# A batch's work laid over its slots anew, all steps written out, and the causal mask of the bank scores added by TensorE

**Profile.** The page is one execution under the profiler, slowest core; times in us unless marked ns, Lnnn a source line. Parts: engine busy times, 40 slices in busy tenths (PEclk is TensorE's granted clock), DMA queues, the critical chain, the costliest instruction groups (busy, mean ns, idle before and its releaser), DMA issues.

```text
span 666.4 us, 17040 instructions
## 1 busy us (share of the span) xinstructions
PE 519.3 (78%) x4293; PEld 342.8 (51%) x4326; DVE 448.7 (67%) x1402; ACT 379.7 (57%) x915; POOL 366.1 (55%) x577
## 2 busy tenths in 40 slices
PE   2168999998798798898797997511599999999930
PEld 0034445454454354354353552211589999989930
DVE  4357767878679579678577783436267777767726
ACT  4316776876776676777676767420255555555520
POOL 7113444754875875865765848574144545454544
PEclk9999999999999899999899998755599999999985
DMA  2434334243243243343376402732222222222228
GB/s 78 107 98 115 102 106 120 89 117 103 87 127 98 82 125 95 105 118 84 100 219 164 128 3 66 246 133 80 50 56 66 59 60 67 59 60 60 60 90 288
DMA packets 61937, 67.79 MB, mean 102 GB/s; under 512 B 8402, under 2 KB 52245, under 8 KB 59456
## 3 DMA queue, kind: packets, MB, share of 16 engines
q1 hardware_dynamic: 56128, 58.22, 31.5%
q0 software_dynamic: 4608, 8.47, 4.0%
q10 hardware_dynamic: 1152, 0.53, 0.3%
HBM read 44.63 MB, written 21.12 MB: 99 GB/s over the span
## 4 chain that ended last, share of the span: by engine, by line
PE 41%; issue 15%; DVE 13%; DMA 13%; POOL 11%; ACT 4%; SPq 1%; POOLq 1%; DVEq 1%; ACTq 0%
DMA result_rows<-yg,ydest 9%; PE pO L843 8%; PE pU L873 7%; PE pS L859 6%; PE pU L991 4%; PE pS L1001 4%; PE pM L831 3%; PE pU L877 3%; POOL pr L595 3%; POOL routed_rows L642 2%; PE pM L921 2%; POOL rstd L607 2%; ACT yg L789 1%; DMA ks<-k_parts 1%; PE pM L946 1%
## 5 line engine op out<-in xcount | busy, mean ns | idle before, releaser
L699 ACT ACTIVATE pr<-pS 128x512 f32<-128x512 f32 (+1 forms) x352 | 188.3, 559 | 81.1 <-PE pS L859 73.4
L873 PE MATMUL pU<-ks,qs 96*128 96x512 bf16 (+3 forms) x512 | 115.9, 307 | 24.2 <-DMA ks<-k_parts 17.5
L655 POOL DMA_INDIRECT result_rows<-yg,ydest x80 | 79.2, 990 | 96.0 <-ACT yg L789 81.1
L843 PE MATMUL pO<-pr,va 128*9 128x512 f32 (+3 forms) x1024 | 94.6, 442 | 26.2 <-POOL pr L595 21.7
L595 POOL TENSOR_SCALAR_AFFINE_SELECT pr<-pr 128x512 f32<-128x512 f32 x128 | 81.2, 638 | 58.5 <-ACT pr L699 56.6
L1062 DVE TENSOR_REDUCE nmax<-pU 128x2 f32<-128x1024 f32 x64 | 78.4, 1225 | 50.1 <-PE pU L877 48.0
L859 PE MATMUL pS<-qs,ks 128*128 128x256 bf16 (+3 forms) x480 | 107.5, 298 | 5.1 <-ACT pr L699 4.2
L642 POOL DMA_INDIRECT routed_rows<-rows,dest x64 | 65.6, 1025 | 53.6 <-DVE res_row L1180 33.8
L1001 PE MATMUL pS<-qs,xnT 128*128 x640 | 87.2, 280 | 0.2 <-issue 0.2
L873 PEld LDWEIGHTS pU<-ks,qs 96*128 96x128 bf16 x512 | 45.5, 99 | 80.5 <-issue 29.9
L877 PE MATMUL pU<-maskneg,identb 128*128 128x256 bf16 (+1 forms) x320 | 82.1, 257 | 0.0
(11 more groups left out here) (168 smaller groups left out, 852.4 us busy)
## 6 DMA issues: line engine op xcount, KB each, us to landing
ks<-k_parts SPq DMA_DIRECT2D x48, 192.0 KB
qs<-q_parts SPq DMA_DIRECT2D x16, 384.0 KB
xg<-routed_rows SPq DMA_DIRECT2D x80, 65.0 KB, 1.9
w1s<-L_ffn_W SPq DMA_DIRECT2D x4, 1024.0 KB, 6.5
ks<-result_rows SPq DMA_DIRECT2D x8, 512.0 KB, 6.7
q_parts<-parts SPq DMA_DIRECT2D x16, 192.0 KB
k_parts<-parts SPq DMA_DIRECT2D x16, 192.0 KB, 2.7
qs<-q_parts SPq DMA_DIRECT2D x16, 192.0 KB
```

The lines of the kernel that those rows point to most:

```text
L655: pool.indirect_dma_start(results[:, :], bass.IndirectOffsetOnAxis(ap=ydest[q][:, 0:1], axis=0), yg[q % 2][:, :], None, bounds_check=2 * B ...
L699: act.activation(prob_of[kb][:, h:h + nh, :], pS[:, (g + i) % 2, 0:nh * QN[kb]].rearrange("p (h q) -> p h q", h=nh), ACT.Exp, scale=SCALE) ...
L843: last = pe.matmul(pO[32 * h:32 * h + HD + 1, kb * P:T], va[pvp][:, kb, G * gm + h, :], prob_of[kb][:, h, :], start=(kb == 0), stop=(kb == ...
L873: pe.matmul(dst, qs[0:MROW, p1, h, qt * P:(qt + 1) * P], ks[0:MROW, p1, h, 0:(qt + 1) * P], start=start, stop=False, skip_group_check=True)
```

**Starting point.**

| what | us |
| --- | --- |
| median of 3 runs | 671.26 |
| lowest, highest | 667.61, 677.35 |
| the profiled execution's own time | 668.21 |
| its span | 666.4 |
| PE busy | 519.3 (78%) |
| DVE busy | 448.7 (67%) |
| ACT busy | 379.7 (57%) |
| POOL (GpSimd) busy | 366.1 (55%) |
| PE busy in 84:140 (written-out batches 0 and 1) | 53.17 of 56 |
| PE busy in 194:248 (looped batches) | 47.47 of 54 |
| issue, share of the chain in 128:177 and in 227:276 (looped) | 20.2%, 20.6% |
| issue, share of the chain in 325:374 (mostly written out) | 5.9% |
| casts of Q's product in looped batches, further starts | 227.11, 275.65 |

**Computes.**

```python
def _layernorm(x, axis=-1, eps=1e-05): ...

x = L0_attn_target                                   # (8, 512, 128) float32
x = x + attn(_layernorm(x), w_qkv, w_proj, b_proj, ln_gamma, ln_beta)
x = x + ffn(_layernorm(x), Wr, br, W1, b1, W2, b2)

def attn(target, ...):                               # H = 16 heads of 8
    q, k, v = split(target @ w_qkv)
    scores = einsum('bhqd,bhkd->bhqk', q, k) * (1.0 / sqrt(8))
    scores = scores * causal - (1.0 - causal) * NEG
    out = softmax(scores) @ v
    y = out @ w_proj + b_proj + target
    return (y - mean(y)) * rsqrt(var(y) + EPS) * ln_gamma + ln_beta

def ffn(tensor, ...):                                # 16 experts, 2 chosen for each row
    gate = top-2 of softmax(tensor @ Wr + br), others 0
    h = relu(einsum('bsd,edh->bseh', tensor, W1) + b1)   # 128 -> 512
    y = einsum('bseh,ehm->bsem', h, W2) + b2             # 512 -> 128
    return einsum('bse,bsem->bsm', gate, y)
```

**Modification.** SEL is dropped. Instead every S group of scores gets one more product, of the bf16 identity with a mask of 0 and -1e30, that accumulates over the diagonal block of each head in pS before the exponential; the PV products wait for the exponential itself. The hardware loop is replaced by written-out steps for all batches. The extra work of a batch sits at other places, some of it a batch later (the last four scatters, half a norm), and a norm's coefficients take two steps on GpSimd rather than four, with two more on VectorE. The list for the end of the attention is changed to match.

```diff
 SLOT = [
     ("S", 0), ("PVL", 1), ("S", 1), ("U", 0), ("x", 0), ("S", 2), ("U", 1), ("S", 3), ("x", 1), ("PVL", 2),
-    ("SEL", 0), ("M", 0), ("S", 4), ("PVL", 3), ("U", 2), ("OE", 0), ("x", 2), ("x", 3), ("S", 5), ("S", 6), ("U", 3),
-    ("N", 0), ("S", 7), ("SEL", 1), ("S", 8), ("x", 4), ("U", 4), ("S", 9), ("PV", 0), ("U", 5), ("SEL", 2), ("x", 5),
-    ("S", 10), ("SPLIT", 0), ("SEL", 3), ("x", 6),
+    ("M", 0), ("S", 4), ("PVL", 3), ("U", 2), ("OE", 0), ("x", 2), ("x", 3), ("S", 5), ("S", 6), ("U", 3),
+    ("N", 0), ("S", 7), ("S", 8), ("x", 4), ("U", 4), ("S", 9), ("PV", 0), ("U", 5), ("x", 5),
+    ("S", 10), ("SPLIT", 0), ("x", 6),
 ]
...
 EXTRA = {
-    (0, 0): [("LOADX", 2), ("T", -2)],
-    (0, 1): [("W10", 0), ("KOUT", 1)],
+    (0, 0): [("LOADX", 2), ("LN3N1", -2)],
+    (0, 1): [("W10", 0), ("KOUT", 1), ("T", -2)],
     (0, 2): [("W12", 0), ("STA", 1)],
     (0, 3): [("XB0", -1), ("R", -2)],
+    (0, 4): [("SCATTER4", -3)],
     (0, 5): [("XB1", -1), ("TOP", -2)],
-    (0, 6): [("A", -1), ("W13", 0)],
+    (0, 6): [("A", -1), ("W13", 0), ("SCATTER5", -3)],
     (1, 0): [("PROJ", -1)],
-    (1, 2): [("STB", 1), ("C", -2), ("SCATTER0", -2), ("COPY", -2)],
-    (1, 3): [("SCATTER1", -2)],
-    (1, 5): [("LN2S0", -1), ("LN2S1", -1)],
-    (1, 6): [("LN2C", -1), ("SCATTER2", -2)],
-    (2, 0): [("LN1S0", 2), ("LN1S1", 2)],
-    (2, 1): [("LN1C", 2), ("SCATTER3", -2)],
-    (2, 2): [("LN2N0", -1)],
-    (2, 3): [("LN2N1", -1), ("X1A", -1)],
-    (2, 4): [("LN1N0", 2), ("LN1N1", 2), ("X1B", -1)],
-    (2, 5): [("LN3S0", -1)],
-    (2, 6): [("X", 2), ("LN3S1", -1)],
-    (3, 0): [("Q", 2), ("SCATTER4", -2), ("SCATTER5", -2)],
-    (3, 1): [("Q2", 2), ("RELOAD", 0)],
+    (1, 2): [("STB", 1), ("SCATTER6", -3)],
+    (1, 3): [("V", 1)],
+    (1, 4): [("LN2S0", -1), ("SCATTER7", -3), ("LEFT", -3)],
+    (1, 5): [("LN2S1", -1)],
+    (1, 6): [("LN2C", -1)],
+    (2, 0): [("C", -2), ("COPY", -2), ("LN2N0", -1)],
+    (2, 1): [("LN2N1", -1), ("SCATTER0", -2)],
+    (2, 2): [("LN1S0", 2), ("X1A", -1)],
+    (2, 3): [("LN1S1", 2)],
+    (2, 4): [("LN1C", 2), ("X1B", -1)],
+    (2, 5): [("LN1N0", 2), ("SCATTER1", -2)],
+    (2, 6): [("LN1N1", 2), ("X", 2)],
+    (3, 0): [("Q", 2), ("LN3S0", -1), ("SCATTER2", -2)],
+    (3, 1): [("Q2", 2), ("LN3S1", -1), ("RELOAD", 0)],
     (3, 2): [("K", 2), ("W11", 0), ("LN3C", -1), ("STORE1", -1)],
-    (3, 3): [("QOUT", 2), ("SCATTER6", -2)],
-    (3, 4): [("K2", 2), ("SCATTER7", -2)],
-    (3, 5): [("LN3N0", -1), ("LN3N1", -1)],
-    (3, 6): [("V", 1), ("LEFT", -2)],
+    (3, 3): [("QOUT", 2), ("SCATTER3", -2)],
+    (3, 4): [("K2", 2)],
+    (3, 6): [("LN3N0", -1)],
 }
...
                 return lambda k: 0 <= b + k < B
-            for b in range(-2, 2):
-                step(b, b % 2, has(b))
-            with eng.Fori(1, B // 2 - 1) as i:
-                step(2 * i, 0, lambda k: True)
-                step(2 * i + 1, 1, lambda k: True)
-            for b in range(B - 2, B):
+            for b in range(-2, B):
                 step(b, b % 2, has(b))
             step(B, 0, None)
...
+            pool.affine_select(out=maskT[:, :, :], in_=maskT[:, :, :], compare_op=ALU.is_ge, fill=MASKED, base=0,
+                               pattern=[[0, G], [1, P]], channel_multiplier=-1).then_inc(s_pc, 1)
...
-                    elif name == "SEL":
-                        n = 4 * b + g
-                        pool.wait_ge(s_e, held(pool, 11 * n + [4, 8, 10, 11][k]))
-                        diag = prob_of[k][:, :, 0:P]
-                        pool.affine_select(out=diag, in_=diag, compare_op=ALU.is_ge, fill=0.0, base=0,
-                                           pattern=[[0, G], [1, P]], channel_multiplier=-1).then_inc(s_sel, 1)
...
                     elif name in ("LN1C", "LN2C", "LN3C"):
                         n, j = b + k, int(name[2]) - 1
-                        pool.wait_ge(s_mv[j], held(pool, n + 1))
+                        pool.wait_ge(s_mv[j], held(pool, 2 * n + 2))
                         pool.wait_ge(s_norm[j], held(pool, n))
-                        pool.tensor_scalar(veps[:, j, :], mv[:, j, :, 1], EPS, None, ALU.add).then_inc(s_coef[j], 1)
-                        pool.wait_ge(s_coef[j], held(pool, 4 * n + 1))
                         pool.tensor_tensor(rstd[:, j, :], veps[:, j, :], neg_half[:, :], ALU.pow).then_inc(s_coef[j], 1)
-                        pool.wait_ge(s_coef[j], held(pool, 4 * n + 2))
-                        pool.tensor_tensor(nmr0[:, j, :], mv[:, j, :, 0], rstd[:, j, :], ALU.mult).then_inc(s_coef[j], 1)
-                        pool.wait_ge(s_coef[j], held(pool, 4 * n + 3))
-                        pool.tensor_scalar(nmr[:, j, :], nmr0[:, j, :], -1.0, None, ALU.mult).then_inc(s_coef[j], 1)
+                        pool.wait_ge(s_coef[j], held(pool, 2 * n + 1))
+                        pool.tensor_tensor(nmr[:, j, :], nmean[:, j, :], rstd[:, j, :], ALU.mult).then_inc(s_coef[j], 1)
                         if j == 0 and isinstance(n, int) and n == 0:
-                            pool.wait_ge(s_coef[j], 4)
+                            pool.wait_ge(s_coef[j], 2)
...
                     elif name == "LEFT":
                         n = b + k
-                        pool.wait_ge(s_sc[pb], held(pool, 64 * (n - pb) + 128))
+                        q = (pb + k) % 2
+                        pool.wait_ge(s_sc[q], held(pool, 64 * (n - q) + 128))
...
-                    pe.wait_ge(s_sel, 4 * slot + kb + 1)
+                    pe.wait_ge(s_e, 11 * slot + [4, 8, 10, 11][kb])
...
                         nh = [1, 1, 2, 4][kb]
                         for j in range(nh):
-                            last = pe.matmul(pS[:, (g + i) % 2, j * QN[kb]:(j + 1) * QN[kb]],
-                                             ks[:, pb, G * g + h + j, kb * P:(kb + 1) * P],
-                                             qs[:, pb, G * g + h + j, kb * P:T], start=True, stop=True)
-                        last.then_inc(s_s, 1)
+                            pe.matmul(pS[:, (g + i) % 2, j * QN[kb]:(j + 1) * QN[kb]],
+                                      ks[:, pb, G * g + h + j, kb * P:(kb + 1) * P],
+                                      qs[:, pb, G * g + h + j, kb * P:T], start=(j == 0), stop=False, skip_group_check=True)
+                        pe.matmul(pS[:, (g + i) % 2, 0:nh * QN[kb]].rearrange("p (h q) -> p h q", h=nh)[:, :, 0:P], identb[:, :], maskT[:, 0:nh, :],
+                                  start=False, stop=True, skip_group_check=True).then_inc(s_s, 1)
...
-                        dve.wait_ge(s_coef[j], held(dve, 4 * n))
+                        dve.wait_ge(s_coef[j], held(dve, 2 * n))
                         dve.wait_ge(s_stat[j], held(dve, n + 1))
                         for i in range(NT):
                             last = dve.bn_aggr(mv[:, j, i, :], stats[:, j, i, :])
                         last.then_inc(s_mv[j], 1)
+                        dve.wait_ge(s_mv[j], held(dve, 2 * n + 1))
+                        dve.tensor_scalar(veps[:, j, :], mv[:, j, :, 1], EPS, None, ALU.add)
+                        dve.tensor_scalar(nmean[:, j, :], mv[:, j, :, 0], -1.0, None, ALU.mult).then_inc(s_mv[j], 1)
```

More of the change, by code:

```diff
@@ L136, in moe_block @@
         maskneg = sb("maskneg", [P, 2, P], BF16)
+        maskT = sb("maskT", [P, G, P], BF16)
         before = sb("before", [P, P], BF16)
@@ L192, in moe_block @@
         rstd = sb("rstd", [P, 3, NT])
-        nmr0 = sb("nmr0", [P, 3, NT])
+        nmean = sb("nmean", [P, 3, NT])
         nmr = sb("nmr", [P, 3, NT])
@@ L304, in moe_block @@
         s_e = sem("bank_exp")
-        s_sel = sem("masked")
         s_pv = sem("pv_done")
@@ L548, in _ @@
             pool.memset(maskneg[:, :, :], 0.0).then_inc(s_pc, 1)
+            pool.memset(maskT[:, :, :], 0.0).then_inc(s_pc, 1)
             pool.memset(before[:, :], 1.0).then_inc(s_pc, 1)
@@ L559, in _ @@
             pool.memset(pad_rows[:, D + 1:D + 2], 0.0).then_inc(s_pc, 1)
-            pool.wait_ge(s_pc, 13)
+            pool.wait_ge(s_pc, 14)
             pool.affine_select(out=ident[:, :], in_=ident[:, :], compare_op=ALU.not_equal, fill=1.0, base=0,
@@ L573, in _ @@
             pool.tensor_copy(tile_no[:, :], iota_i[:, 3 * E:3 * E + 1]).then_inc(s_pc, 1)
-            pool.wait_ge(s_pc, 22)
+            pool.wait_ge(s_pc, 24)
             pool.tensor_copy(identb[:, :], ident[:, :]).then_inc(s_const, 1)
@@ L681, in norm @@
             def norm(j, n, dst, src, half):
-                act.wait_ge(s_coef[j], 4 * n + 4)
+                act.wait_ge(s_coef[j], 2 * n + 2)
                 for i in range(2 * half, 2 * half + 2):
@@ L739, in do @@
                     elif name in ("LN3N0", "LN3N1"):
-                        q = (pb + 1) % 2
+                        q = (pb + k) % 2
                         if isinstance(n, int):
@@ L834, in step @@
             def step(b, pb, has):
-                if has is not None and has(0):
-                    last_use[0] = (s_v, b + 1)
```

(2 more changed lines are left out.)

**After the run.** Run time stayed within half a per cent, up by 0.47%.

| | before | after |
| --- | --- | --- |
| median of 20 runs, us | 670.92 | 673.82 |
| lowest, highest, us | 666.23, 677.35 | 671.77, 679.21 |
| profiled execution, its time and span, us | 668.21, 666.4 | 675.93, 673.0 |

The ratio of after to before is 1.0047, with a 95% interval from 1.0024 to 1.007. The change costs about 3 us, clear of the measurement's uncertainty.

A forecast was written before the change was run, and what follows sets the result against it. TensorE was taken to pace the attention. A 13 us gain in four rolled batches, less 11 us lost elsewhere, left 2 us; 5 us from slot ends and norms made 7 us, about 664 us, range 646 to 681.

The forecast's parts named there:

- another 3 us of idle time that an even spread closes: Rolled attention batches: TensorE idle time that evenly spread extra work would remove, 3 us in each of four batches.
- The masks' pitch: Attention, TensorE: 352 mask products, 11 a slot, at 0.06 to 0.22 us; 3.7 us a batch, 29 us in all.
- two batches that it called full: Written-out attention batches where TensorE has no slack, so the masks are paid whole: 7 us for the two.
- The loop: Rolled batches: issue is 10 us of the chain against 3 us written out; part of this overhead goes, overlapping the selection waits.
- waits for the selections: TensorE waiting for GpSimd's selections: 19.0 us, all in the rolled stretch, some 4.7 us a batch, removed by the change.
- The router work: Attention batches: explains about 2.5 us of the 6.5 us between a rolled batch and a written-out one without it.
- The last term: Shorter ends of slots, and normalizations with two GpSimd steps fewer: perhaps 5 us more gain.
- The forecast's opposite case: Attention: no TensorE slack to close, issue stays, 29 us of masks against 19 us of removed waits: 681 us; no separate chance.

**Why the prediction was wrong.**

The prediction was 664 us with a range of 646 to 681 us and a gain of 7 us. The time lay in the range, but on the other side of no change: 673.8 us against 670.9 us, a loss of 3 us. The parts do not come out as they were summed.

**The main cause of the loss is the new spread of the work**, the places at which norms, projections and router steps stand beside the scores. The kernel before, with its loop written out and the masks by TensorE but the old spread, takes 660.0 us, and 660.3 us with the new steps for the norms' coefficients. The kernel after takes 673.8 us. So the spread costs 13.5 us, where the forecast gave it a gain of 3 us in each of four batches. That step of the prediction failed: "another 3 us of idle time that an even spread closes". TensorE had only 1.15 us idle in a full batch of the old spread with the masks, and has 2.9 us in the kernel after.

The spread moved the first norm (LN1) of the batch two ahead to later places, so that its scaling on ScalarE ends right before TensorE's transposes of its result. Moved there alone, in the old spread, it took the kernel from 660.3 to 671.1 us and gave TensorE the same 10.2 us of waits as the kernel after has, in seven batches. It is thus enough by itself for 10.9 us. It isn't all that keeps the kernel after slow: with LN1 put back there, the time fell only to 671.3 us. TensorE then waited 1.2 us in each full batch for the router's place step to leave the shared bank pM. With that step back too it waited 0.8 us instead at V, the product that forms the values (673.6 us). With V back too it waited 1.3 us in one piece, behind ScalarE's second norm, whose scaling the change had moved to right behind its coefficients (671.0 us). So the moves that are left then (the transposes T, the second and third norm, the scatters and the list for the attention's end) also cost 10.7 us together. The costs of the moves cover each other. The one batch without router work shows LN1 alone: 47.2 us in the kernel after, 45.45 us with LN1 put back, 45.5 us in the old spread. How much each of the other moves costs by itself wasn't tried.

**The masks' pitch was sized rightly, and their cost far too high.** Eleven products a slot at 0.06, 0.11 and 0.22 us gave 29 us; the masks alone raised TensorE's busy time by 22.3 us in the kernel after and by 22.8 us in the written-out kernel. The forecast charged 26 us: 7 us in two batches that it called full, 4 us in the last two, 15 us in the four rolled ones. In the batch without router work 3.1 us of 3.7 us were indeed paid (42.4 to 45.5 us). In full batches of the old spread, written out, the masks replaced the selections for 0.4 us (46.8 to 47.2 us), because TensorE had 3.9 us idle there, 2.3 us of it waiting for those selections. The whole replacement cost 4.5 us (655.5 to 660.0 us). In the new spread the masks are dearer: without them the kernel after takes 659.2 us, 14.6 us less.

**The loop was sized too high for a batch.** Issue was 21% of the looped batch's chain and 6.0% after writing out; the forecast took 4 us a batch from it and from what it shares with the waits for the selections. Those waits it had as 4.7 us a rolled batch, with all 19.0 us there; they are 3.9 us in each, and 3.1 us of the total stand behind the loop. Written out alone, a full batch fell from 49.45 us on the mean to 46.8 us, 2.6 us. The router work, which it put at 2.5 us a batch, is the difference of 46.8 and 42.4 us: 4.4 us. The kernel fell from 671.5 to 655.5 us. The two profiled executions are only 12.8 us apart (668.2 and 655.4 us): four batches account for 10.4 us of it, and 3.5 us lie behind the first load of routed rows (195.5 and 192.0 us), with the same code there. Why is open; in the other kernels that part took 190.8 to 194.7 us.

**The last term was nothing.** The forecast hoped for up to 5 us from shorter ends of slots and from norms with two GpSimd steps fewer. The new norm steps alone changed 660.0 to 660.3 us. The shorter ends of slots weren't tried apart.

**The forecast's opposite case was near in its number and wrong in its mechanism.** It had 29 us of masks against 19 us of removed waits, with the issue time staying. In truth the masks cost little and the issue time went; the gain was given back by waits of the new spread.

**That the forecast came within 10 us is luck.** By its own terms the kernel without the new spread and norm steps would take 681 us: 671, 26 more for the masks, 16 less for the loop and the selections. It takes 660.0 us, 21 us less. From there the forecast took 17 us off, and the runs put 13.8 us on. The two errors, of 21 and 31 us, work against each other.

By runs that add one part each: 671.5 us before, 655.5 us written out, 660.0 us with the masks, 660.3 us with the norm steps, 673.8 us with the spread. Each cost is thus that of a part on top of the ones before it, and in another order it can differ, as the masks show (4.5 and 14.6 us).

**What to carry to other kernels.**

When independent work is moved over the places of engines that each go through a fixed order, count the distance from each step to the one that needs it on another engine, not only the work in each stretch: a scaling that ended right before its use on TensorE made waits of up to 1.5 us in seven batches and cost 10.9 us in all, though TensorE's work didn't change. Measure a change of three parts part by part: here one part gained 16 us and another lost 13.5 us, and the sum, 3 us, looked like nothing. A move whose taking back gains nothing isn't cleared by that, as another wait can have taken the place of its own. A product of TensorE that replaces work of another engine may be put where TensorE already seems full, if it falls into the idle time that the replaced step had caused.

**What the runs showed of the hardware.**

- A hardware loop over a long body cost this kernel 16 us of 671 us. Issue time fell from 21.4% to 6.0% of a batch's chain of waits when it was written out. It stood ahead of GpSimd's and VectorE's small steps, up to 1.13 us ahead of one of 0.24 us, and TensorE's waits for GpSimd's selections were 19.8 us with the loop and 11.8 us without.
- The granted clock fell from 1.00 to 0.66 of full in the 5 us that followed 5 us with TensorE busy for 2.78; that is part of the time at 1.2 GHz. The batch took 1.7 us longer than its neighbour, and TensorE was busy 1.5 us longer with as many products. With the loop written out two kernels still had such a dip in full batches: the one with the selections back in the new spread, and the one with LN1 back in it, whose first full batch has 0.66 in 175:180 and took 50.8 us where its others took 49.1.
- One scaling on ScalarE that waited 1.77 us for its coefficients held up the exponentials behind it, whose inputs were ready, and TensorE for 1.34 us. The Trainium skill, page "TensorE: Matmul & The Clock Gate", section "Architectural detail: the array is 16× 32×32, not 1× 128×128", states that ScalarE's and VectorE's queues are strictly first in, first out; the two timelines agree.
- One of GpSimd's instructions stood 4.9 us behind a wait for a scatter that GpSimd itself had started; with the selections back in the new spread such waits came to 22.7 us, and the kernel took 22 us more.
- TensorE took 3.2 us more of mask products into a batch of 46.8 us for 0.4 us of time.
